# Gate stage with early constant products on TensorE, expert counts on TensorE, last inverse roots on ScalarE, last row on VectorE

## The diff under test

The initial fill of the rows comes in three pieces, with minus ones on one side; TensorE multiplies them 24 times before the first turn, 7 times before the turn of tile 4 and 3 times before that of tile 8. Norming of group 1 is put ahead of the statistics of group 2. The gate copy has two buffers. The running maximum is scanned from a second turned copy in PSUM, and the negated copy on ScalarE is gone; the other numbers of `keep_clock` change, and the first log decay no longer waits for `exps_in`. The counts of each expert are summed by five small products on TensorE and copied by ScalarE, where VectorE had a reduction and an addition. The router's bias comes by one product for both tiles. For the last batch the two inverse roots, and for the one before it the second, are computed on ScalarE by Ln and Exp; the last row is wholly written by VectorE. Signs are adapted where the maximum is no longer negated.

```diff
+        gT = sb("gT", [P, 2, LDG * P], F32, early)
         fold = sb("fold", [P, 32], F32, early)
-        a_row, na_row = gT[0:BH, 0:S], gT[0:BH, S:2 * S]
-        nm_row = sb("nm_row", [BH, S], F32, early)
+        a_row, rest_row = gT[0:BH, 0, 0:S], gT[0:BH, 0, S:2 * S]
+        m_row = sb("m_row", [BH, S], F32, early)
...
-                if (b := batch_at(step, 3)) is not None:
+                if (b := batch_at(step, 3)) is not None and b < NBATCH - 1:
                     pool.wait_ge(x1_stats, b + 1)
                     if b >= 1:
                         pool.wait_ge(row_ready, b)
-                    link(nc.gpsimd.tensor_scalar(rs_1[:, :], mv_1[:, :, 1], LN_EPS, None, ALU.add))
-                    nc.gpsimd.tensor_tensor(rs_1[:, :], rs_1[:, :], eps_half[:, 0:2], ALU.pow).then_inc(rs_1_ready, 1)
+                    if b < NBATCH - 2:
+                        link(nc.gpsimd.tensor_scalar(rs_1[:, :], mv_1[:, :, 1], LN_EPS, None, ALU.add))
+                        nc.gpsimd.tensor_tensor(rs_1[:, :], rs_1[:, :], eps_half[:, 0:2], ALU.pow).then_inc(rs_1_ready, 1)
                     pool.wait_ge(rs_1_ready, b + 1)
-                    for i in range(1 if b == NBATCH - 1 else 0, 2):
+                    for i in range(2):
...
-                if (b := batch_at(step, 2)) is not None:
+                if (b := batch_at(step, 2)) is not None and b < NBATCH - 1:
...
-                if g >= 1:
-                    act.wait_ge(gates_done, g)
-                nc.scalar.activation(gT[:, :], gate_bank(g), ACT.Copy).then_inc(gT_copied, 1)
+                if g >= 2:
+                    act.wait_ge(gates_done, g - 1)
+                nc.scalar.activation(gT[:, g % 2, :], gate_bank(g), ACT.Copy).then_inc(gT_copied, 1)
...
-            nc.scalar.activation(na_row[:, :], ps_o[0:BH, 0:S], ACT.Copy, scale=-1.0).then_inc(na_copied, 1)
             nc.scalar.activation(a_row[:, :], ps_o[0:BH, 0:S], ACT.Copy).then_inc(a_copied, 1)
...
+            def inverse_root(rs, mv):
+
+                link(nc.scalar.activation(rs[:, :], mv[:, :, 1], ACT.Ln, bias=ln_eps[:, 0:1]))
+                return nc.scalar.activation(rs[:, :], rs[:, :], ACT.Exp, scale=-0.5)
...
+                if (b := batch_at(step, 3)) == NBATCH - 2:
+                    act.wait_ge(x1_stats, b + 1)
+                    act.wait_ge(row_ready, b)
+                    inverse_root(rs_1, mv_1).then_inc(rs_1_ready, 1)
...
+                if (b := batch_at(step, 6)) is not None and b + 1 < NBATCH:
+                    act.wait_ge(count_done, b + 1)
+                    nc.scalar.activation(before[:, b + 1, :], ps_f[:, COUNTS:COUNTS + E], ACT.Copy).then_inc(counted, 1)
...
+                if (b := batch_at(step, 2)) == NBATCH - 1:
+                    act.wait_ge(h_stats, b + 1)
+                    inverse_root(rs_h, mv_h).then_inc(h_rstd, 1)
+                if (b := batch_at(step, 3)) == NBATCH - 1:
+                    act.wait_ge(x1_stats, b + 1)
+                    act.wait_ge(row_ready, b)
+                    inverse_root(rs_1, mv_1).then_inc(rs_1_ready, 1)
...
-            for tile in (rows_l, rows_r):
-                nc.vector.memset(tile[:, :].bitcast(U32), 0x3F803F80).then_inc(rows_set, 1)
+            nc.vector.memset(rows_l[:, 0:512].bitcast(U32), MINUS_ONES).then_inc(rows_set, 1)
+            nc.vector.memset(rows_l[:, 512:].bitcast(U32), MINUS_ONES).then_inc(rows_set, 1)
+            nc.vector.memset(rows_r[:, :].bitcast(U32), ONES).then_inc(rows_set, 1)
...
+            tokens_normed(1)
             tokens_stats(2)
-            tokens_normed(1)
...
-            dve.wait_ge(na_copied, 1)
-            nc.vector.tensor_tensor_scan(nm_row[:, :], na_row[:, :], na_row[:, :], 3.0e38, ALU.min, ALU.min).then_inc(m_scanned, 1)
+            dve.wait_ge(a_turned, 2)
+            dve.wait_ge(pad_ready, 1)
+            nc.vector.tensor_tensor_scan(m_row[:, :], ps_f[0:BH, 256:256 + S], pad_row[0:BH, 0:S], -3.0e38, ALU.max,
+                                         ALU.add).then_inc(m_scanned, 1)
...
-                dve.wait_ge(picked, b + 1)
-                link(nc.vector.tensor_reduce(chosen[:, :], hot[:, :, :, :].rearrange("p i k e -> p e (i k)"), AX_X, ALU.add))
-                nc.vector.tensor_tensor(before[:, b + 1, :], before[:, b, :], chosen[:, :], ALU.add).then_inc(counted, 1)
...
-            def last_row_half():
+
+            def last_row():
 
                 b = NBATCH - 1
                 dve.wait_ge(rs_1_ready, b + 1)
                 dve.wait_ge(rows_out[(b - ROWS) % 2], 64 * ((b - ROWS) // 2 + 1))
-                nc.vector.tensor_scalar(row[:, b % ROWS, 0, 0:D], x_all[:, 2 * b, :], mv_1[:, 0, 0:1], rs_1[:, 0:1],
-                                        ALU.subtract, ALU.mult).then_inc(half_ready, 1)
+                for i in range(2):
+                    last = nc.vector.tensor_scalar(row[:, b % ROWS, i, 0:D], x_all[:, 2 * b + i, :], mv_1[:, i, 0:1],
+                                                   rs_1[:, i:i + 1], ALU.subtract, ALU.mult)
+                last.then_inc(row_ready, 1)
...
+            def warm_clock(n, bank, cols=512):
+
+                for _ in range(n):
+                    mm(bank, rows_l[:, 0:P], rows_l[:, 0:cols], start=True, stop=True, skip_group_check=True)
...
+            pe.wait_ge(rows_set, 1)
+            warm_clock(24, ps_s[:, 0:512])
+            pe.wait_ge(consts, 1)
             for t in range(NT):
+                if t == LDG:
+                    warm_clock(7, ps_o[:, :])
+                if t == 2 * LDG:
+                    warm_clock(3, ps_o[:, :])
...
-            keep_clock(3, ps_s[:, 0:512])
+            keep_clock(1, ps_s[:, 0:512])
             pe.wait_ge(acol_ready, 1)
             for i in range(2):
                 last = nc.tensor.transpose(ps_o[0:BH, i * P:(i + 1) * P], acol[:, i, :], ident[:, :])
             last.then_inc(a_turned, 1)
-            keep_clock(6, ps_s[:, 0:512])
+            for i in range(2):
+                last = nc.tensor.transpose(ps_f[0:BH, 256 + i * P:256 + (i + 1) * P], acol[:, i, :], ident[:, :])
+            last.then_inc(a_turned, 1)
+            keep_clock(3, ps_s[:, 0:512])
             pe.wait_ge(m_scanned, 1)
             for i in range(2):
-                last = nc.tensor.transpose(ps_a[:, i * BH:(i + 1) * BH], nm_row[:, i * P:(i + 1) * P],
+                last = nc.tensor.transpose(ps_a[:, i * BH:(i + 1) * BH], m_row[:, i * P:(i + 1) * P],
                                            ident[0:BH, 0:BH])
             last.then_inc(m_turned, 1)
             scores(0)
 
-            keep_clock(5, ps_a[:, 512:1024])
+            keep_clock(8, ps_a[:, 512:1024])
             pe.wait_ge(mtok_ready, 1)
-            mm(ps_a[:, 512:512 + BH], last_row[:, :], mtok[:, 0, :], start=True, stop=True).then_inc(ref_ready, 1)
+            mm(ps_t[:, 0:BH], last_row[:, :], mtok[:, 0, :], start=True, stop=True).then_inc(ref_ready, 1)
...
                 if u == 0:
-                    pe.wait_ge(exps_in, 1)
-                    keep_clock(4, ps_a[:, 0:512])
+                    keep_clock(3, ps_a[:, 0:512])
                     pe.wait_ge(rows_in, 96)
...
+            def counts(b):
+
+                at = ps_f[:, COUNTS:COUNTS + E]
+                mm(at, identb[:, :], before[:, b, :], start=True, stop=False, skip_group_check=True)
+                for i in range(2):
+                    for k in range(2):
+                        last = mm(at, identb[:, :], hot[:, i, k, :], start=False, stop=(i + k == 2), skip_group_check=True)
+                last.then_inc(count_done, 1)
...
+                    mm(ps_r[:, 0:2 * E], last_row[:, :], br_2[:, :], start=True, stop=False, skip_group_check=True)
                     for i in range(2):
-                        mm(ps_r[:, i * E:(i + 1) * E], ones[0:1, :], br_b[0:1, :], start=True, stop=False, skip_group_check=True)
                         for k in range(KC):
                             last = mm(ps_r[:, i * E:(i + 1) * E], rowT[:, k, i * P:(i + 1) * P], wr_sb[:, k, :],
                                       start=False, stop=(k == KC - 1), skip_group_check=True)
                     last.then_inc(router_done, 1)
                     if step >= UNITS:
-                        keep_clock(17 if b == NBATCH - 2 else 4, ps_s[:, 0:512])
+                        keep_clock(13 if b == NBATCH - 2 else 4, ps_s[:, 0:512])
...
+                if (b := batch_at(step, 6)) is not None and b + 1 < NBATCH:
+                    pe.wait_ge(f_taken, min(b + 3, NBATCH))
+                    counts(b)
```

More of the change, by code:

```diff
@@ L28 @@
 MASKED = -1.0e30
+ONES, MINUS_ONES = 0x3F803F80, 0xBF80BF80
 DROPPED = 1.0e6
@@ L133, in build_program @@
         lns = sb("lns", [P, D], F32, first)
-        br_b = sb("br_b", [P, E], F32, first)
+        br_2 = sb("br_2", [P, 2 * E], F32, first)
         wr_sb = sb("wr_sb", [P, KC, E], F32, first)
         eps_half = sb("eps_half", [P, LDG], F32, first)
+        ln_eps = sb("ln_eps", [P, 1], F32, first)
```

(55 more changed lines are left out.)

## What the kernel has to compute

```python
# x, ctx: (8, 256, 256); 8 heads of width 32; all float32
q = layernorm(x); k = v = ctx                      # per batch of 256 tokens
ig, fg   = gates of concat(q, k, v)                # input and forget gate of every head
cs       = cumsum(log_sigmoid(fg))
log_D    = where(tril, cs[s] - cs[t], -inf) + ig[t]
m        = max over t of log_D                     # running maximum
C        = (q k^T / sqrt(32)) * exp(log_D - m)
h        = C / (max(|sum C|, exp(-m)) + 1e-6) @ v
x        = x + layernorm(h) * ln_scale
xf       = layernorm(x)                            # 2048 tokens
topv, topi = top_k(xf @ Wr + br, 2); gates = softmax(topv)
rank     = number of earlier tokens of the same expert; kept if rank < 512
out_e    = gelu(xg_e @ W1[e] + b1[e]) @ W2[e] + b2[e]   # 8 experts, 512 slots, hidden 1024
x        = x + sum of gate * out_e, added back at the tokens
```

## Baseline

| what | value |
|---|---|
| median of 3 runs | 367.12 us (364.22 to 369.45) |
| profiled execution, its own time | 369.55 us |
| its span | 367.6 us |
| TensorE (matmuls) | busy 335.1 us, 91% |
| TensorE weight loads | busy 272.6 us, 74% |
| VectorE | busy 226.7 us, 62% |
| GpSimd | busy 206.0 us, 56% |
| ScalarE | busy 197.3 us, 54% |
| chain that ended last | TensorE 83%, VectorE 5%, DMA 3%, issue 3% |

### Its profile

The page is one execution under the profiler, slowest core; times in us unless marked ns, Lnnn a source line. Parts: engine busy times, 40 slices in busy tenths (PEclk is TensorE's granted clock), DMA queues, the critical chain, the costliest instruction groups (busy, mean ns, idle before and its releaser), DMA issues.

```text
span 367.6 us, 6728 instructions
## 1 busy us (share of the span) xinstructions
PE 335.1 (91%) x2354; PEld 272.6 (74%) x2354; DVE 226.7 (62%) x554; ACT 197.3 (54%) x380; POOL 206.0 (56%) x279
## 2 busy tenths in 40 slices
PE   0698889899999999899999999999999999999960
PEld 0565456678788775447989999989899999998960
DVE  6760745989799798405576665766656666684320
ACT  1345556576766652306665666666566666565500
POOL 3461540336566757643864575965748658584670
PEclk9999859998999899989999999999999999999995
DMA  5950094001122211827644454555444552000110
GB/s 179 351 181 2 20 339 129 30 30 68 50 73 74 89 46 57 283 85 253 173 122 154 135 167 129 145 181 139 150 131 138 181 153 62 23 22 16 49 59 14
DMA packets 34249, 43.03 MB, mean 117 GB/s; under 512 B 4354, under 2 KB 27600, under 8 KB 34088
## 3 DMA queue, kind: packets, MB, share of 16 engines
q1 hardware_dynamic: 28648, 32.84, 29.2%
q0 software_dynamic: 4608, 9.53, 7.7%
q10 hardware_dynamic: 960, 0.23, 0.3%
HBM read 30.71 MB, written 14.81 MB: 124 GB/s over the span
## 4 chain that ended last, share of the span: by engine, by line
PE 83%; DVE 5%; DMA 3%; issue 3%; POOL 2%; ACT 1%; SPq 1%; POOLq 0%; DVEq 0%; ACTq 0%
PE ps_s L1145 24%; PE ps_a L1162 11%; PE ps_f L1162 5%; PE ps_o L1162 5%; PE ps_o L1026 5%; PE ps_s L908 4%; PE ps_s L957 4%; DMA x_all<-in_x_dram 3%; PE ps_a L1012 2%; PE ps_a L1015 2%; PE ps_x L1074 2%; PE ps_x L1124 2%; PE ps_x L1052 2%; PE ps_a L1176 2%; PE ps_f L1110 1%
## 5 line engine op out<-in xcount | busy, mean ns | idle before, releaser
L884 DVE TENSOR_TENSOR w_lo<-w_raw,w_hi 128x512 fp32r<-128x512 f32 x56 | 42.7, 762 | 56.1 <-ACT w_hi L624 56.0
L618 ACT ACTIVATE g_f<-ps_s,b_cols 128x512 f32<-128x512 f32 x64 | 44.1, 688 | 61.8 <-PE ps_s L1145 61.6
L469 POOL DMA_INDIRECT acc<-out_dram,token x32 | 36.3, 1133 | 28.7 <-DMA out_dram<-res,token 20.5
L891 DVE TENSOR_TENSOR g_lo<-g_f,g_hi 128x512 fp32r<-128x512 f32 x64 | 49.0, 766 | 5.3 <-ACT g_hi L628 5.3
L1145 PE MATMUL ps_s<-x_hi,w_hi 128*128 128x512 f32 x128 | 51.0, 399 | 0.3 <-DVE x_lo L848 0.3
L479 POOL DMA_INDIRECT out_dram<-res,token x32 | 34.0, 1062 | 30.8 <-DVE res L875 23.9
L1145 PE MATMUL ps_s<-x_lo,w_hi 128*128 128x512 f32 x128 | 50.4, 394 | 0.0
L1145 PE MATMUL ps_s<-x_hi,w_lo 128*128 128x512 f32 x128 | 50.3, 393 | 0.0
L416 POOL DMA_INDIRECT slots<-row,slot_i x32 | 32.9, 1028 | 25.8 <-DVE slot_i L756 14.6
L628 ACT ACTIVATE g_hi<-g_f 128x512 fp32r<-128x512 f32 x64 | 39.8, 622 | 0.3
L624 ACT ACTIVATE w_hi<-w_raw 128x512 fp32r<-128x512 f32 x56 | 34.8, 622 | 0.0
(11 more groups left out here) (216 smaller groups left out, 791.0 us busy)
## 6 DMA issues: line engine op xcount, KB each, us to landing
w_raw<-in_L_ffn_W_dram SPq DMA_DIRECT2D x64, 256.0 KB, 3.0
slots<-pad_row SPq DMA_DIRECT2D x1, 4160.0 KB, 15.4
xg<-slots SPq DMA_DIRECT2D x7, 520.0 KB, 4.3
x_all<-in_x_dram SPq DMA_DIRECT2D x4, 512.0 KB, 9.5
c_all<-in_ctx_dram SPq DMA_DIRECT2D x4, 512.0 KB, 9.7
out_dram<-x_all SPq DMA_DIRECT2D x8, 256.0 KB, 2.3
b_b<-in_L_ffn_b_dram SPq DMA_DIRECT2D x1, 1024.0 KB, 7.0
xg<-slots SPq DMA_DIRECT2D x4, 130.0 KB, 2.2
```

Source lines behind the costliest of these rows:

```text
L469: nc.gpsimd.indirect_dma_start(acc[:, t, :], None, out_rows, bass.IndirectOffsetOnAxis(ap=token[:, e % 3, t:t + 1], axis=0), bounds_check= ...
L618: nc.scalar.activation(g_f[:, g % 3, :], ps_s[:, (g % 2) * CAP:(g % 2 + 1) * CAP], ACT.Gelu, bias=b1_cols[:, g:g + 1]).then_inc(gelu_done, 1)
L884: nc.vector.tensor_tensor(w_lo[(e + 1) % 2][:, j, :], w_raw[:, j, :], w_hi[(e + 1) % 2][:, j, :].bitcast(F32), ALU.subtract).then_inc(w_lo ...
L891: nc.vector.tensor_tensor(g_lo[:, g % HJ, :], g_f[:, g % 3, :], g_hi[:, g % HJ, :].bitcast(F32), ALU.subtract).then_inc(g_lo_ready, 1)
```

## Expected

In gate stage and drain no engine is full and a chain through several sets the end; in the attention loop TensorE is full. 367.1 - 4 - 1 - 1.5 - 2 = 358.6 us, range 353.5 to 364.5.

## On the chip

New time over old: 0.9717, so faster.

| what | before | after |
|---|---|---|
| median | 368.16 us (364.22 to 369.45, 4 runs) | 357.38 us (355.98 to 357.69, 4 runs) |
| profiled execution, its span | 369.55 us, 367.6 us | 357.51 us, 355.8 us |
| last gate turn ends | 35.86 us | 31.71 us |
| first log decay starts | 47.49 us | 42.23 us |
| 16th unit's products of the attention start | 136.17 us | 125.36 us |

The ratio is 0.9717 with a 95% interval of 0.9635 to 0.98: the kernel became 10.8 us faster by the medians, and the profiled spans differ by 11.8 us. The other 22 have a median of 365.94 us; against that the gain is 8.6 us, and the kernel before differs from run to run by more than the changed one (362.4 to 367.5 us, with mean granted clocks of 0.960 to 0.975).

The account below looks back on a forecast made before the run.

Parts of the forecast that it names:

- TensorE is full in the attention loop: Attention loop: TensorE was taken to be full, so added count products, copies and their waits would land on a full engine.
- the single bias product about pays for the count products, 0 us: Attention loop: time saved by the single bias product about equals the time of the added count products; 0 us.
- The gate stage gains 4 us: Gate stage: earlier norming of group 1, early constant products raising the clock, and the second gate buffer together save 4 us.
- The share given to the clock: Gate stage: part of the 4 us, from early constant products raising TensorE's half clock before the turns; no separate size given.
- The negated copy and the wait for the exponents bring 1 us: After the gate stage: the negated copy and the wait for the exponents go, saving 1 us.
- The clock is held up from 45 to 60 us, 1.5 us: At 45 to 60 us: granted clock, 0.55 then 0.76 before, is held up; half of about 3 us counted, 1.5 us.
- The full price of 3 us: At 45 to 60 us: holding the clock up for that whole stretch would give about 3 us.
- The drain gains 2 us: Drain: roots on ScalarE and VectorE no longer wait behind GpSimd's scatters; placing about 3 us earlier, 2 us counted.

Follow-up runs that it names:

- The other 22: Further runs of the unchanged kernel before, 26 less four that took over 1.5% more than its fastest; median 365.94 us.

## Review

### Why the time was forecast right and a step of the forecast was not

Forecast were 358.6 us with a range of 353.5 to 364.5; measured were 357.38. The main cause of the outcome is one that the forecast had put at nothing: **the router's bias, added by one product of 128 rows instead of two products of one row, gives about half of the gain.** With that part alone in the old kernel the time fell by 3.4 us (365.00 to 361.57), and with the one-row products put back into the changed kernel it rose by 6.1 us (357.38 to 363.45); the whole gain is 8.6 to 10.8 us, by which runs of the old kernel one takes. The rest comes ahead of the attention loop.

- **TensorE is full in the attention loop (right), and the single bias product about pays for the count products, 0 us (wrong).** This is the step that failed. From the fifth unit's products of the attention to the sixteenth's, the loop fell from 62.35 to 57.16 us. The five count products take 0.14 us per batch; a router fell from 1.64 to 1.04 us, which is four times as much. Six routers in that stretch are 3.6 us, five times the count products take back 0.7, and TensorE now stands still for 0.9 us of the loop (56.27 of 57.16 us busy), half of it in waits for ScalarE: about 2.0 us arrived. The other 3.1 us are the clock. In the kernel before, two pairs of steps took 12.42 us (84.70 to 97.12 and 118.81 to 131.23) where an undisturbed pair took 10.85 (102.99 to 113.84): 1.57 us each, behind a fall of the granted clock to 0.50.
- **What ties the clock to the single row.** In the profiled executions of the three kernels with one-row products (the old one, the old one with the early products, the changed one with the one-row products put back) the clock fell twice within the loop (to 0.50 in windows of 1 us), each time between a router's products and the end of the attention's behind it; the loop took 62.35, 62.68 and 62.85 us. In the four with one product of 128 rows (the changed kernel, without the early products, with the old drain, and the old kernel with that product alone) it never fell there (1.00): 57.16, 57.18, 57.21 and 57.15 us. Each is one execution. With two products of 128 rows it did not fall either, 57.83 us, and the kernel took 357.35 us. So the number of products does not explain it. Busy time does not either: in the kernel before, TensorE was busy for 62.32 of the loop's 62.35 us and the clock fell, in the old kernel with the new bias product for 55.09 of 57.15 and it did not. So a busy share near 100% did not mean full speed here. How the row would bring the clock down was not measured. Nor is the row the only way to a fall: all eight profiles but one (the old kernel with the early products) have a fall to 0.50 between 42 and 57 us, and in the drain or at its end the clock fell once, to 0.50, in all three kernels with the one-row products, but also in two without them (the changed kernel with the old drain, and the old one with the new bias product).
- **A one-row product is slow in itself (why is not shown).** The first bias product of a router takes 0.32 us until the next product starts when it has one row, and 0.15 when it has 128. A router with the same two products takes 1.64 us with one row and 1.26 with 128. No run shows what TensorE does in that time.
- **The gate stage gains 4 us (right in size).** The last gate turn ended 4.15 us earlier, 31.71 against 35.86. The share given to the clock was too large in the end: without the early products that turn ended at 33.61, so norming group 1 first and the second gate buffer together bring 2.2 us and the early products 1.9. Of these, 0.7 us are left at the fifth unit already, and the kernel without them takes 358.02 us. What took the rest lies between the first log decay and the fifth unit, where the clock was at half (0.50) for some 7 us in the profile of the changed kernel and for some 3 without the early products. In the old order the early products bring 0.2 us at the last gate turn, with the clock at half from about 17 to 23 us in that profile (0.50 in 18 to 22), and 365.55 against 366.16 us in all, which is not clear of noise. Why the clock fell there is open. It is not set by the program alone: the changed kernel and the one with the one-row bias products put back are the same up to the first router, and only the second had such a stretch, from 11 to 15 us.
- **The negated copy and the wait for the exponents bring 1 us (right in size, in part for another reason).** From the product that makes the decay's reference row to the first log decay it is 1.68 us, 2.71 before. But the old kernel with the early products alone took 2.16 there, with the clock whole (1.00) where the old kernel's was at half (0.50 in 46 to 48), so about half of that microsecond is the clock.
- **The clock is held up from 45 to 60 us, 1.5 us (wrong).** It fell all the same, to 0.59 in 45 to 52 against 0.55 before. From the first log decay to the fifth unit only 0.4 us were won. The full price of 3 us was read well: over all eight profiles that stretch took 23.1 us with no fall in it, 24.7 or 24.8 with some 3 us at half clock, 25.7 to 26.0 with 7, and 26.3 to 27.0 with 10. What failed is that the change would hold the clock up.
- **The drain gains 2 us (wrong).** From the sixteenth unit to the last placing it takes 17.97 us against 18.51. Even that half microsecond is not the drain's own: with all of the drain's parts taken back it took 17.87 us and the kernel 357.51, and the old kernel with the new bias product alone took 17.86, since the two routers behind the loop became quicker too (the first takes 1.01 us in that kernel against 1.71 before). The root and the row are quicker (1.5 us from the end of the statistics to the end of the row against 2.7 before), but the root of the batch before the last keeps ScalarE waiting for 4.29 us, and the copy behind it, which TensorE needs for the last unit, comes 1.3 us late.
- **The sum.** In the profiled pair the terms are 4.2 us (gate stage), 1.0 (to the log decay), 0.4 (to the fifth unit), 5.2 (loop), 0.5 (drain) and 0.4 behind the last placing, together 11.8 us (rounded) against a forecast of 8.5. The total was near by luck: 5.2 us that were not forecast came beside 2.6 us that were and did not come.

### What to carry to other kernels

Look at the smallest products of a stage in which TensorE sets the pace: each of two products of one row that add a bias cost 0.3 us and, with them in the loop, came stretches at half clock; the same bias by one product over all 128 rows, with a matrix that picks one row, cost 0.14. Count the granted clock per slice beside the busy share before a loop is called full: a busy share of 100% hid 3 us. Compare more than one execution before a clock fall is put down to a change. Work moved to an engine that is idle on average must be looked at by its place in that engine's program: here a wait that began 4.29 us before its data were there made the copy behind it 1.3 us late.

### What the runs showed of the hardware

- Two products of 1 x 8 float32 elements ahead of a router cost it 1.64 us, two of 128 x 8 1.26 us, one of 128 x 16 1.04 us.
- In the attention loop TensorE was busy for 62.32 of 62.35 us and its clock still fell to half (0.50) twice. Falls in the loop came only in the kernels with the one-row products: six in three profiled loops, none in five others. With them put back, the mean clock was 0.965 or 0.966 in all ten runs, against 0.974 to 0.979 in the four of the changed kernel. The mean clock alone does not tell where a fall is: the profiled run of the old kernel with the new bias product also has 0.965, with no fall in its loop.
- A fall costs 1.57 us of the loop, and the attention's 16 products take 1.98 us in it and 1.09 us outside.
- The first 24 products of 512 columns took 7.86 us from 1.26 us on, and after them the first turns took 0.41 us where they took 0.66 without. This did not last in every profile: of the five kernels with the early products, two had the clock at half (0.50) for some microseconds between 11 and 23 us.
- The early products brought 1.9 us at the last gate turn and 0.6 us of the whole time by the medians.
